# An attention and mixture kernel on one core: an earlier reciprocal deviation on GpSimd, and identity products on TensorE in two places

### Which function is being tuned?

```python
x = x + _L0_xattn_ref(_layernorm(x), ctx_768, ...)   # the block of the change
x = x + _L0_ffn_ref(_layernorm(x), w_gate, w_up, w_down)
x = x + _L1_xattn_ref(_layernorm(x), ctx_768, ...)
x = x + _L1_ffn_ref(_layernorm(x), ...)

def _L0_xattn_ref(query, key_value, Wq, bq, Wk, bk, Wv, bv, Wo, bo):
    q, k, v = ...                                    # projections, split in 16 heads of 8
    attn = jnp.einsum('bhqd,bhkd->bhqk', q, k) * scale
    attn = jax.nn.softmax(jnp.clip(attn, -CLAMP, CLAMP), axis=-1)
    x = jnp.einsum('bhqk,bhkd->bqhd', attn, v).reshape(B, Nq, Cq)
    return x @ Wo + bo

def _layernorm(x, axis=-1, eps=1e-05):
    return (x - mean) / jnp.sqrt(var + eps)
```

### What was edited?

On GpSimd the reciprocal deviation of the first four tiles is taken behind unit 34, the last of the seventh group, and no longer behind unit 37. VectorE takes the statistics for it ahead of the weights' conversion. TensorE gets 16 identity products behind the wait for both halves of the queries, and 2, 3 and 2 of them between the steps that follow the last group.

```diff
@@ GpSimd
-                if v == NU * (NI - 1) + 2:
+                if v == NU * (NI - 1) - 1:
                     ln_batch(2, 0)
@@ TensorE
+            def hold_clock(k, n):
+
+                for _ in range(n):
+                    pe.matmul(bank(k, R), ident[:, :], ident[:, :], start=True, stop=True)
...
             pe.wait_ge(S("q"), B)
+            pe.wait_ge(S("k_stack"), 1)
+            hold_clock(0, 16)
             for g in range(2):
                 stack_queries(0, g, stack_bank[g])
...
             ffn_step(0, 0)
+            hold_clock(5, 2)
             turn_heads_sum(3)
+            hold_clock(5, 3)
             turn_heads(1)
+            hold_clock(5, 2)
             project(1)
             ffn_step(0, 1)
...
-            def hold_clock(k, n):
-
-                for _ in range(n):
-                    pe.matmul(bank(k, R), ident[:, :], ident[:, :], start=True, stop=True)
@@ VectorE
+            ln_stats_batch(2, 0)
             ffn_weights()
-            ln_stats_batch(2, 0)
             normalise(2)
```

### What did one profiled run look like?

How to read it: one execution, slowest core, us unless ns; L and a number is a source line. 1 busy time by engine, 2 the same in 40 slices (tenths; PEclk the granted TensorE clock), 3 DMA queues, 4 the chain that set the end, 5 groups by cost and what they waited for, 6 DMA issues and landing times.

```text
span 299.5 us, 4138 instructions
## 1 busy us (share of the span) xinstructions
PE 246.5 (82%) x1250; PEld 172.9 (58%) x1250; DVE 221.8 (74%) x587; ACT 156.3 (52%) x396; POOL 162.6 (54%) x205
## 2 busy tenths in 40 slices
PE   1649799989869868879887997699999999989981
PEld 0516565555435527656445775477787878767750
DVE  7596777798535788774579879568777766869796
ACT  4126586556644445752428215366556565675760
POOL 5562178744582332492303454686657667665773
PEclk9996899999997999999999979999999999999996
DMA  6599200000000000000000000000000000000000
GB/s 203 95 274 290 71 4 0 0 2 0 1 0 2 0 0 0 3 0 0 3 0 0 2 0 0 2 0 1 0 2 2 0 0 2 1 0 18 21 18 19
DMA packets 16183, 7.76 MB, mean 26 GB/s; under 512 B 3041, under 2 KB 16033, under 8 KB 16161
## 3 DMA queue, kind: packets, MB, share of 16 engines
q1 hardware_dynamic: 14737, 6.40, 8.8%
q10 hardware_dynamic: 1424, 1.10, 1.2%
HBM read 6.97 MB, written 0.52 MB: 25 GB/s over the span
## 4 chain that ended last, share of the span: by engine, by line
PE 41%; DVE 34%; POOL 9%; ACT 7%; issue 4%; DMA 2%; SPq 1%; DVEq 0%; POOLq 0%; ACTq 0%
PE PS L1152 5%; PE PS L1153 5%; PE PS L1154 5%; DVE ACO L1609 4%; PE PS L729 4%; POOL PT L396 4%; PE PS L855 2%; POOL ACP L453 2%; PE PS L841 2%; PE PS L808 2%; ACT YS L695 2%; DVE ACD L1606 2%; DVE hmx L1531 2%; DVE mx L1305 2%; PE PS L1177 2%
## 5 line engine op out<-in xcount | busy, mean ns | idle before, releaser
L453 POOL TENSOR_TENSOR ACP<-ACP,YS 128x384 f32<-128x384 f32 x48 | 48.5, 1011 | 15.7 <-ACT YS L695 13.2
L695 ACT ACTIVATE YS<-PS,RW 128x384 f32<-128x384 f32 (+2 forms) x96 | 39.9, 472 | 28.3 <-PE PS L1154 23.2
L1606 DVE SCALAR_TENSOR_TENSOR ACD<-PS,RW,ACD 128x128 f32<-128x128 f32 (+2 forms) x88 | 41.4, 471 | 7.9 <-PE PS L1154 5.4
L1152 PE MATMUL PS<-WEh,XTh 128*128 128x512 f32 x96 | 42.1, 438 | 2.7 <-ACT YS L695 2.0
L396 POOL TENSOR_SCALAR PT<-PT 128x512 f32<-128x512 f32 x40 | 25.2, 630 | 27.7 <-ACT PT L540 25.7
L1153 PE MATMUL PS<-WEl,XTh 128*128 128x512 f32 x96 | 38.4, 400 | 0.0
L1154 PE MATMUL PS<-WEh,XTl 128*128 128x512 f32 x96 | 38.3, 399 | 0.0
L1305 DVE TENSOR_REDUCE mx<-PS 128x4 f32<-128x616 f32 x32 | 24.6, 793 | 10.1 <-PE PS L808 9.9
L540 ACT ACTIVATE PT<-PS 128x512 f32<-128x512 f32 x40 | 22.5, 597 | 9.9 <-PE PS L841 9.2
L1152 PEld LDWEIGHTS PS<-WEh,XTh 128*128 128x128 f32 x96 | 18.5, 192 | 7.1 <-ACT YS L695 2.5
L695 ACT ACTIVATE YS<-PS,RWO 128x128 f32<-128x128 f32 x64 | 18.1, 371 | 7.2 <-PE PS L1154 7.1
(11 more groups left out here) (292 smaller groups left out, 568.9 us busy)
## 6 DMA issues: line engine op xcount, KB each, us to landing
WE<-in_L_ffn_q_proj SPq DMA_DIRECT2D x4, 256.0 KB, 5.3
WE<-in_L_ffn_k_proj SPq DMA_DIRECT2D x4, 256.0 KB, 5.4
WE<-in_L_ffn_v_proj SPq DMA_DIRECT2D x4, 256.0 KB, 5.3
OE<-in_L_ffn_o_proj SPq DMA_DIRECT2D x4, 256.0 KB, 5.3
X<-in_x SPq DMA_DIRECT2D x2, 256.0 KB, 3.1
WL<-in_L_xattn_W_f ACTq DMA_DIRECT2D x1, 512.0 KB, 4.8
out<-X SPq DMA_DIRECT2D x8, 64.0 KB, 1.5
WL<-in_L_xattn_W_f ACTq DMA_DIRECT2D x1, 256.0 KB, 4.9
```

What stands on the lines that cost most here:

```text
L453: added = pool.tensor_tensor(acc, first, part(e), ALU.add)
L695: last = act.activation(YS[:, slot, base + off:base + off + z - a], bank(2 + n % RING, z - a, off), ACT.Copy, scale=w[:, t, e:e + 1])
L1152: pe.matmul(bank(k), xh, wh, start=True, stop=False)
L1606: ins = v.scalar_tensor_tensor(acc, src, w, acc, ALU.mult, ALU.add)
```

### How fast was the old version?

| what | value |
| --- | --- |
| time, median of 3 | 302.97 us (302.71 to 303.0) |
| profiled execution, its own time | 301.25 us |
| its span in the profile | 299.5 us |
| TensorE (PE) busy | 246.5 us, 82% of the span |
| VectorE (DVE) busy | 221.8 us, 74% |
| ScalarE (ACT) busy | 156.3 us, 52% |
| GpSimd (POOL) busy | 162.6 us, 54% |
| chain that ended last | PE 41%, DVE 34%, POOL 9%, ACT 7% |

### What was expected?

Both changed places were taken to lie on the chain of waits, with TensorE's stacking and ScalarE's copies at the first scores. +3.5 at the front and -2.5 in the last group gave +1.0, so 304.0 us, range 301.1 to 306.0.

### What happened to the run time?

Change in run time: +0.56%.

The kernel became slower: 304.78 us (median, 303.22 to 306.67) against 302.99 us of the kernel before, measured beside it. The ratio is 1.0056, with a 95% interval of 1.0031 to 1.0081, or 1.7 us. A second measurement on the chip of the last experiments gave 1.006 (1.0017 to 1.0102).

A forecast was written before the change was run, and what follows sets the result against it.

The forecast's parts named there:

- The front's size: First scores: sixteen products behind the queries' hand-over run to about 29 us; last stacked copy near 34 instead of 30.5, +3.5 us.
- The earlier deviation: Last group: GpSimd's 1.02 us power moves from between two boundings to where GpSimd waits for probabilities, about -1.0 us.
- The clock at the projection: Behind last group: filled gaps prevent the 90 us clock drop; projection 2.03 to 1.0, gate products 2.53 to 1.7, -1.8 us.
- The products that stick out: Last group: the first two products stick out behind ScalarE's copy by some 0.3 us.
- the last group's term: Last group: power's move, clock kept up and products sticking out together give -2.5 us.
- The way to a faster kernel that the prediction named: Front: products restore the clock near 25 us through the first maxima; front costs only 0.7 us, 301.2 us; faster: 0.3.

### Why the prediction came out right, and what in it was wrong

The forecast was 304.0 us, 1.0 us slower, as +3.5 us at the first scores and -2.5 us in the last group. The kernel took 304.78 us against 302.99, by the ratio 1.7 us slower.

**The main cause is the place of the sixteen identity products.** They stand behind the wait for the queries, on TensorE, which everything else then waits for. They take 6.44 us there, most of it at 1.2 GHz, and the stacking behind them gets only part of that back: from the queries' hand-over to the last stacked copy it was 7.96 us before and 12.02 us after. With the same sixteen products ahead of the wait they took 3.73 us of TensorE's idle time, that stretch became 5.91 us, and the whole kernel 3.3 us faster than the one before instead of 1.7 us slower. Without them, the rest of the change was 1.9 us faster (ratio 0.9937). So they cost 3.6 us in place, taken between the ratios 1.0056 and 0.9937. Part of the 3.3 us is the rest of the change: ahead of the wait the products made the kernel 1.4 us faster than without them (299.13 against 300.53 us), and the intervals of these two overlap.

**The front's size.** The sum had 3.5 us, from products of 0.51 us at the low clock, a clock that rises near 28 us, and ScalarE's copies of 0.52 us as the pace of the rest. The mechanism held: the products took 6.44 us where 6.4 was forecast, the clock rose between 28 and 30 us, and the copies paced the end (six of them in 3.03 us on the chain). The trace has 4.06 us up to the last copy.

Up to the second group the lag grew to 5.49 us, and in that stretch the low clock lasted longer: the granted clock was 0.50 throughout 40 to 46 us, and before only throughout 36 to 38. The products need not be the reason for that: with only the seven products of the last group added, and none at the front, it was 0.50 throughout 34 to 40 us. From the hand-over to the second group's logits the four traces with no products at the front took 18.64 to 19.13 us, the three with the sixteen products behind the wait 23.06 to 24.25, which is 3.9 to 5.6 us more. Over whole runs the sixteen products cost 3.6 us with the rest of the change in place and 5.9 us when added alone (four runs, 4.3 to 7.6), so 3.5 us was right with the rest in place and may be too little by itself. Which runs have which later drops of the clock is not known.

**The earlier deviation.** The step had -1.0 us, the power's 1.02 us taken from between two boundings. It was mis-sized: by itself the move was worth 1.5 us (ratio 0.9951, 0.7 to 2.3 us), and every trace that has it is 1.5 us shorter between the second group's logits and the last value product. The 1.5 us lie in two places. From the seventh group's value products to the last it takes 5.96 to 5.98 us with the move and 7.03 or 7.04 without, and that 1.1 us is the forecast step. From the second group's logits to the seventh group's value products it takes 36.1 us and not 36.6, and this half microsecond was left out; it is in VectorE's order. Before, the weights' conversion on VectorE fell on GpSimd's boundings. Timeline of the kernel before, then of the one after:

```profile
75.33 2.49 POOL L396 TENSOR_SCALAR PT<-PT 128x512 f32<-128x512 f32 x3 [0.61 <-ACT PT L540]
...
76.60 0.75 DVE L1393 TENSOR_SCALAR WGf<-WGi 128x1152 f32<-128x1152 int32 x1
...
77.87 1.06 PE L855 MATMUL PS<-PT,VM 128*32 128x512 f32 x8 [0.48 <-POOL PT L396]
```

```profile
82.20 2.02 POOL L396 TENSOR_SCALAR PT<-PT 128x512 f32<-128x512 f32 x3 [0.61 <-ACT PT L540]
...
84.27 1.06 PE L862 MATMUL PS<-PT,VM 128*32 128x512 f32 x8
...
84.66 0.73 DVE L1398 TENSOR_SCALAR WGf<-WGi 128x1152 f32<-128x1152 int32 x1
84.83 0.61 POOL L358 TENSOR_SCALAR vare<-mv 128x4 f32<-128x4 f32 x1 [0.61 <-DVE mv L1217]
```

Three boundings took 2.49 us with the conversion among them and 2.02 us without, and TensorE's value products of the seventh group waited 0.48 us for the last. With the statistics first, the conversion comes after the boundings. It now falls on the small operation ahead of the power, which took 0.61 us beside it and 0.19 us in the kernel before; there it holds up no value product. The Trainium skill, in "SBUF — State Buffer", section "SBUF: two separate sides", says that VectorE and GpSimd share a port pair, and that a GpSimd instruction or a VectorE instruction of certain kinds (one in a 2-port mode, say), whichever starts first, holds the pair for its whole length. The 0.47 and 0.42 us here fit that; in which mode the conversion ran no trace shows. No run separated the order on VectorE from the move on GpSimd, so how the 1.5 us divide is read from the traces.

**The clock at the projection.** The step had -1.8 us, because the seven products would fill TensorE's gaps. In the trace the clock did stay at 2.4 GHz, and the projection took 1.16 us and not 2.03. Two things in the step failed. The saving is 1.28 us where the chain reaches the statistics for the third norm: from the last value product to the first gate's SiLU it is 1.56 us (7.77 against 9.33), but the chain then runs over the second half's norm on VectorE and GpSimd. And the products need not be the reason: with the deviation's move alone, and no products, the clock stayed up in the trace as well, and that stretch was 30.44 us with none of them against 30.55 with them. Over whole runs the products added alone gave 0.9995 of the time before (0.9962 to 1.0029), and beside the move they leave 0.4 us of the last group's 1.9, which the intervals do not tell from nothing. So a gain from them is not shown. Whether they would pay over many executions stays open.

**The products that stick out** behind ScalarE's copy were put at 0.3 us. In the trace the projection starts 4.86 us after the last value product and not 4.75, which is 0.11.

For the last group -2.5 us was forecast and -1.9 measured, for the front +3.5 and +3.6, so both terms missed towards slower and together make the 0.7 us between forecast and measurement. Inside the last group's term two misses cancel in part: the move gave 1.5 us and not 1.0, and the products, less what sticks out, left 0.4 and not 1.5 (1.8 less 0.3). That the sum came so close is to that extent luck. The way to a faster kernel that the prediction named, that the products would bring the clock back near 25 us and keep it up through the first maxima (301.2 us), did not come: it was still at 1.2 GHz in 26 to 28 us.

### What carries over to other kernels?

Products that only keep TensorE's clock up belong ahead of the wait that ends its idle time, and should be done before that wait is over. Behind the wait they are work on the chain, here mostly at the low clock: sixteen of them cost 3.6 us, and ahead of it the same kernel was 5.1 us faster. When a small operation is moved on one engine, look at what its neighbour runs at that moment: by the traces about a third of the move's 1.5 us came from a conversion on VectorE that no longer fell on GpSimd's boundings.

### What did the runs show of the hardware?

- The clock can fall when TensorE is at work again after idle time. With the deviation alone TensorE idled for 4.1 us and the stretch 22 to 24 us was still at 1.00; the drop came in 24 to 26 us (0.62), when it was stacking. The Trainium skill, "TensorE: Matmul & The Clock Gate", section "What's actually happening", says that the clock is set by how busy the engine has been recently and has only two levels; stretches here that lie within one level read 0.50 or 1.00, which agrees on the levels.
- The same idle time does not always end in a drop: before the last stage's second tile TensorE idles about 2.5 us in the traces of before and after, and the clock fell in the second alone; in the traces of the other kernels it fell as well. With that one drop the rest of the kernel took 1.2 to 1.5 us longer (118.36 to 118.69 us to the end, against 117.18).
- Beside the weights' conversion on VectorE (0.73 to 0.75 us) three boundings (the instructions that bound the exponentials) on GpSimd took 2.49 us and not 2.02, and a small operation on GpSimd 0.61 us and not 0.19.
- The same program's mean clock differs between executions (0.962 to 0.970 for the whole change), and its runs near 0.962 were some 2 us longer than those near 0.969, so one trace of each kernel does not settle a difference of that size.
